# First layer's output product as three f32r products, and the second layer's attention sums turned back last in a step

### Which function is being tuned?

```python
xn = _layernorm(x)
x = x + L0_attn(xn, Wq, Wk, Wv, Wo) + L0_ffn(xn, ...)
xn = _layernorm(x)
x = x + L1_attn(xn, ...) + L1_ffn(xn, ...)

# L0_attn: 16 heads of 128, rope, causal softmax
attn = softmax(where(causal, NEG_INF, einsum('bhqd,bhkd->bhqk', q, k) * scale))
ctx = einsum('bhqk,bhkd->bhqd', attn, v).transpose(0, 2, 1, 3).reshape(b, s, H * HD)
return ctx @ Wo
# L0_ffn: 64 experts of width 96, 6 of them per token, and a shared expert

# L1_attn: 16 heads of 16, rope, a layernorm of q and k per head, degree 4
a = tril(einsum('bhnd,bhmd->bhnm', q, k) ** degree)
return (einsum('bhnm,bhmd->bhnd', a / sum(a, -1), v)) @ w_out
# L1_ffn: ternary weights, gelu, width 1024, a 4-bit rounding of the result
```

### What was edited?

In the first layer ScalarE copies the context to a high part in f32r, and VectorE makes the low part from bank 7 as its first work of the next step. The output weights are split into high and low parts once in each pair of heads, after step 4. The output product becomes `mm3`. In the second layer the "back" tasks move from the front of a step's list to its end. The probabilities and their turned copies are packed more tightly in SBUF (new offsets `QROW`, `KROW`), and a few temporary tensors share space; sizes and counts of that work stay the same.

```diff
-        1: [("back", b - 1, 3), ("hid", b, 2), ("hid", b, 3)],
-        2: [("oT", b - 1, 0), ("oT", b - 1, 1), ("hid", b, 4), ("hid", b, 5)],
-        3: [("out", b - 1, 0), ("hid", b, 6), ("hid", b, 7)],
-        4: [("back", b, 0), ("turn", b, 2, 0), ("turn", b, 2, 1), ("out", b - 1, 1), ("xT", b + 1, 0), ("xT", b + 1, 1)],
+        1: [("hid", b, 2), ("hid", b, 3), ("back", b - 1, 3)],
+        2: [("hid", b, 4), ("hid", b, 5), ("oT", b - 1, 0), ("oT", b - 1, 1)],
+        3: [("hid", b, 6), ("hid", b, 7), ("out", b - 1, 0)],
+        4: [("turn", b, 2, 0), ("turn", b, 2, 1), ("out", b - 1, 1), ("xT", b + 1, 0), ("xT", b + 1, 1), ("back", b, 0)],
...
-        7: [("back", b, 1), ("turn", b, 3, 0), ("turn", b, 3, 1), ("v", b + 1, 0)],
+        7: [("turn", b, 3, 0), ("turn", b, 3, 1), ("v", b + 1, 0), ("back", b, 1)],
...
-        10: [("back", b, 2), ("y", b, 1)],
+        10: [("y", b, 1), ("back", b, 2)],
...
# ScalarE, end of a step
-                    nc.scalar.copy(ctxT[(j - 2) % 4][:], bank(7)).then_inc(ctx_rdy, 1)
+                    nc.scalar.copy(ctxT_hi[(j - 2) % 4][:], bank(7)).then_inc(ctx_rdy, 1)
...
+                    if j == 4:
+                        act.wait_ge(wo_ld, 16 * (i + 1))
+                        nc.scalar.copy(wo_hi[:], wo[:]).then_inc(wo_high, 1)
...
# VectorE, ahead of the maxima of a step
+                if inner or 3 <= g <= STEPS + 2:
+                    dve.wait_ge(ctx_rdy, g - 2)
+                    v.tensor_tensor(ctxT_lo[(j - 3) % 4][:], bank(7), low(ctxT_hi[(j - 3) % 4][:]), ALU.subtract).then_inc(ctx_split, 1)
...
+                    if j == 4:
+                        dve.wait_ge(wo_high, i + 1)
+                        v.tensor_tensor(wo_lo[:], wo[:], low(wo_hi[:]), ALU.subtract).then_inc(wo_split, 1)
...
# TensorE, output product
-                        pe.wait_ge(ctx_rdy, g - 3)
-                        pe.wait_ge(wo_ld, 16 * (i + 1) if j >= 5 else 16 * i)
+                        pe.wait_ge(ctx_split, g - 3)
+                        pe.wait_ge(wo_split, i + 1 if j >= 5 else i)
...
-                            last = mm(bank(2, t % 2 * D, (t % 2 + 1) * D), ctxT[(j - 5 + h) % 4][:, t * P:(t + 1) * P], wo[:, h, :], start=h == 0, stop=h == 1)
+                            m, rows = (j - 5 + h) % 4, slice(t * P, (t + 1) * P)
+                            last = mm3(bank(2, t % 2 * D, (t % 2 + 1) * D), ctxT_hi[m][:, rows], ctxT_lo[m][:, rows], wo_hi[:, h, :], wo_lo[:, h, :], h == 0, h == 1)
...
# TensorE, ahead of the next product into bank 7
-                    need(pe, ctx_rdy, g - 2)
+                    need(pe, ctx_split, g - 2)
```

More of the change, by code:

```diff
@@ L61 @@
 QBANK = [0, 0, 1, 2]
+QROW = [0, 128, 384, 768]
 KBLOCK = [(0, 512), (640, 384), (1280, 256), (512, 128)]
+KROW = [0, 640, 1024, 512]
 ROUNDS = 3
@@ L91, in step_tasks @@
         rows[5], rows[6], rows[9], rows[10] = [("y", b, 0)], [("y", b, 1)], [], [("back", b, 2)]
-        rows[7], rows[8] = rows[7][:-1] + [("peak", b, 0)], [("peak", b, 1)]
+        rows[7], rows[8] = rows[7] + [("peak", b, 0)], [("peak", b, 1)]
     return [task for task in rows[s] if 0 <= task[1] < B]
@@ L225, in build @@
         wo = sb("wo", [P, 2, D])
+        wo_hi = sb("wo_hi", [P, 2, D], F32R)
+        wo_lo = sb("wo_lo", [P, 2, D], F32R)
         qr = sb("qr", [P, S])
@@ L233, in build @@
         rl = sb("rl", [P, 4])
-        pr = [sb(f"pr{n}", [P, 4 * 512]) for n in range(2)]
-        pT = sb("pT", [P, 3 * 512])
-        ctxT = [sb(f"ctxT{n}", [P, S]) for n in range(4)]
+        pr = [sb(f"pr{n}", [P, 10 * P]) for n in range(2)]
+        pT = sb("pT", [P, 10 * P])
+        ctxT_hi = [sb(f"ctxT_hi{n}", [P, S], F32R) for n in range(4)]
+        ctxT_lo = [sb(f"ctxT_lo{n}", [P, S], F32R) for n in range(4)]
         routing = ExitStack()
@@ L258, in build @@
         pos1 = sb("pos1", [P, TT, E], BF16)
-        prod = [sb(f"prod{n}", [P, TT, E]) for n in range(2)]
+        prod = [kept, probs]
         slotf = sb("slotf", [P, TOPK, TT])
@@ L281, in build @@
         grow = sb("grow", [P, GATHER_RING, D])
-        tmask = sb("tmask", [P, TPART])
-        tsign = sb("tsign", [P, TPART])
+        tmask, tsign = (w[:].rearrange("p e k n -> p (e k n)")[:, 0:TPART] for w in wgu)
         tabs = sb("tabs", [P, TPART])
@@ L338, in build @@
         score_ps, max_rdy, prob_rdy, inv_rdy, norm_rdy = (sem(n) for n in ("score_ps", "max_rdy", "prob_rdy", "inv_rdy", "norm_rdy"))
+        wo_high, wo_split, ctx_split = sem("wo_high"), sem("wo_split"), sem("ctx_split")
         pT_ps, pT_act, pT_dve, ctx_ps, ctx_rdy, out_ps, out_add = (sem(n) for n in ("pT_ps", "pT_act", "pT_dve", "ctx_ps", "ctx_rdy", "out_ps", "out_add"))
@@ L516, in attend @@
                     for qb in range(4):
-                        c, n = QBLOCK[qb]
+                        c, n = QROW[qb], QBLOCK[qb][1]
                         row = pr[(j - 1) % 2][:, c:c + n]
@@ L654, in attend @@
                         need(act, pT_ps, 3 * (g - 2))
-                        nc.scalar.activation(pr[(j - 1) % 2][:, c:c + n], ps[:, 3 * 512 + c:3 * 512 + c + n], ACT.Exp, bias=nmax[:, qb:qb + 1],
+                        nc.scalar.activation(pr[(j - 1) % 2][:, QROW[qb]:QROW[qb] + n], ps[:, 3 * 512 + c:3 * 512 + c + n], ACT.Exp, bias=nmax[:, qb:qb + 1],
                                              accum_out=lsum[:, qb:qb + 1]).then_inc(prob_rdy, 1)
@@ L676, in attend @@
                         need(act, ctx_ps, g - 2)
-                        nc.scalar.copy(pT[:, c:c + w], ps[:, 3 * 512 + c:3 * 512 + c + w]).then_inc(pT_act, 1)
+                        nc.scalar.copy(pT[:, KROW[kb]:KROW[kb] + w], ps[:, 3 * 512 + c:3 * 512 + c + w]).then_inc(pT_act, 1)
                 if experts:
@@ L1498, in attend @@
                             for qb in range(kb, 4):
-                                s = QBLOCK[qb][0] + kb * P
+                                s = QROW[qb] + kb * P
                                 o = 3 * 512 + c + (qb - kb) * P
@@ L1519, in attend @@
                             pe.wait_ge(pT_dve, g - 1)
-                        c, w = KBLOCK[kb]
+                        c, w = KROW[kb], KBLOCK[kb][1]
                         last = mm(bank(7, kb * P, S), unit_v[:, kb, hh * HD:(hh + 1) * HD], pT[:, c:c + w], start=n == 0, stop=n == 3)
```

### What does the profiler show before the change?

How to read it: one execution, slowest core, us unless ns; L and a number is a source line. 1 busy time by engine, 2 the same in 40 slices (tenths; PEclk the granted TensorE clock), 3 DMA queues, 4 the chain that set the end, 5 groups by cost and what they waited for, 6 DMA issues and landing times. The chain is left out here.

```text
span 1408.0 us, 22375 instructions
## 1 busy us (share of the span) xinstructions
PE 1225.6 (87%) x7632; PEld 916.5 (65%) x7632; DVE 906.6 (64%) x1517; ACT 662.0 (47%) x1391; POOL 706.9 (50%) x704
## 2 busy tenths in 40 slices
PE   3958869999999999999999989899975879787885
PEld 2836657777877777777777767666753555555552
DVE  5488955664664655556788876767656755647354
ACT  2432324544544445445444445566525647384552
POOL 1335854544544544545566657767833516243334
PEclk9888879999999999999999999999997879889796
DMA  7000021211221131121122113222310000000001
GB/s 243 1 1 1 2 59 53 100 65 54 82 69 49 36 115 53 48 99 36 34 84 89 37 28 67 31 38 59 41 22 0 1 0 1 1 1 1 0 2 60
DMA packets 27838, 62.17 MB, mean 44 GB/s; under 512 B 5601, under 2 KB 12258, under 8 KB 27362
## 3 DMA queue, kind: packets, MB, share of 16 engines
q1 hardware_dynamic: 18690, 38.58, 8.1%
q0 software_dynamic: 7760, 21.11, 7.0%
q10 hardware_dynamic: 1296, 1.36, 0.3%
HBM read 52.64 MB, written 8.39 MB: 43 GB/s over the span
## 5 line engine op out<-in xcount | busy, mean ns | idle before, releaser
L519 POOL TENSOR_SCALAR pr<-pr,rl 128x128 f32<-128x128 f32 (+3 forms) x256 | 221.2, 876 | 2.3 <-DVE rl L984 1.6
L655 ACT ACTIVATE pr<-ps,nmax 128x128 f32<-128x128 f32 (+3 forms) x256 | 131.9, 524 | 153.4 <-DVE nmax L969 139.1
L512 POOL TENSOR_TENSOR qs<-qs,rope_q 128x512 f32<-128x512 f32 x64 | 83.1, 1298 | 228.9 <-ACT qs L668 228.9
L1464 PE MATMUL ps<-kr,qr 128*128 128x128 f32 (+3 forms) x512 | 179.0, 473 | 0.0
L1521 PE MATMUL ps<-pT,vt 128*128 128x512 f32 (+3 forms) x512 | 157.0, 449 | 13.9 <-DVE pT L1012 12.0
L1521 PEld LDWEIGHTS ps<-pT,vt 128*128 128x128 f32 x512 | 97.4, 197 | 72.1 <-issue 36.2
L581 POOL TENSOR_SCALAR_AFFINE_SELECT sq<-sq 128x512 f32<-128x512 f32 (+1 forms) x48 | 51.3, 1068 | 176.6 <-ACT sq L723 176.6
L969 DVE TENSOR_REDUCE nmax<-ps 128x1 f32<-128x128 f32 (+3 forms) x256 | 114.6, 486 | 39.0 <-PE ps L1465 34.2
L1450 PE MATMUL ps<-wo,ctxT 128*128 128x256 f32 x512 | 129.3, 398 | 10.8 <-DVE acc L947 10.1
L979 DVE TENSOR_TENSOR qr<-ps,rope_q 128x512 f32<-128x512 f32 x64 | 44.1, 690 | 134.3 <-PE ps L1312 53.7
L688 ACT COPY ctxT<-ps 128x512 f32<-128x512 f32 x64 | 37.4, 585 | 195.3 <-PE ps L1521 195.3
(11 more groups left out here) (226 smaller groups left out, 3011.5 us busy)
## 6 DMA issues: line engine op xcount, KB each, us to landing
wgu<-in_wgu SPq DMA_DIRECT2D x32, 384.0 KB, 3.3
wraw<-in_wqkv SPq DMA_DIRECT2D x9, 768.0 KB, 4.5
wdn<-in_wdn SPq DMA_DIRECT2D x32, 192.0 KB, 3.3
expert_rows<-eo POOLq DMA_DIRECT2D x32, 128.0 KB, 3.0
acc<-in_x SPq DMA_DIRECT2D x4, 512.0 KB, 5.9
xn_rows<-xn SPq DMA_DIRECT2D x4, 512.0 KB, 3.4
wo<-in_wo SPq DMA_DIRECT2D x8, 256.0 KB, 2.6
grow<-expert_rows,slot POOLq DMA_INDIRECT x96, 3.7
```

What stands on the lines that cost most here:

```text
L512: nc.gpsimd.tensor_tensor(t[:], t[:], table[:, 1, :], ALU.mult).then_inc(crossed, 1)
L519: nc.gpsimd.tensor_scalar(row, row, rl[:, qb:qb + 1], 1.0, ALU.mult, ALU.mult).then_inc(norm_rdy, 1)
L655: nc.scalar.activation(pr[(j - 1) % 2][:, c:c + n], ps[:, 3 * 512 + c:3 * 512 + c + n], ACT.Exp, bias=nmax[:, qb:qb + 1], accum_out=lsum[: ...
L1464: mm(ps[:, 3 * 512 + c:3 * 512 + c + n], qr[:, qb * P:(qb + 1) * P], kr[:, 0:n], start=True, stop=False)
```

### How fast was the old version?

| what | value |
| --- | --- |
| time, median of 3 runs | 1411.75 us (1397.32 to 1414.88) |
| the profiled execution's own time | 1409.66 us, span 1408.0 us |
| PE busy | 1225.6 us, 87% |
| DVE busy | 906.6 us, 64% |
| POOL busy | 706.9 us, 50% |
| ACT busy | 662.0 us, 47% |
| output product in f32 (L1450) | 512 matmuls, 129.3 us busy, 24.9 us of idle ahead of their weight loads |
| copy of the context (L688, ACT) | 64, mean 585 ns |
| one low part by VectorE, 128x512 from PSUM (L1137) | two in 1.29 us |

### What was predicted before the run?

TensorE was taken to bound the first layer where the output product lies. From 1411.75 us, 10 us (16 saved, 6 given back) and the second layer's 12 us were taken off: about 1390 us, range 1371 to 1405 us.

### Faster or slower?

Faster: a run takes 0.61% less time than it did.

The changed kernel takes 1395.97 us (median of 20 runs, 1387.5 to 1402.21). The kernel before, run 20 times as well, takes 1402.53 us (1397.32 to 1414.88), less than its first three runs showed. The ratio of the two sets of runs is 0.9939, 95% interval [0.9914, 0.9963]: 0.6% or 8.6 us faster; the two medians alone are 6.6 us apart. The profiled execution has a span of 1399.2 us.

The account below looks back on a forecast made before the run.

Parts of the forecast that it names:

- TensorE bounds the first layer, and a half of the product falls from 1.73 to 1.48 us.: First layer's output product on TensorE: f32r saves 0.25 us in each of 64 halves, 16 us at most.
- The subtraction hides in the expert steps, and costs 6 us in the others.: First layer, VectorE: 64 subtractions of about 0.65 us, hidden in expert steps; 6 us given back in last pairs, routing, shared expert.
- The second layer gains 12 of 32 us of waits.: Second layer, "back" last: of 32 us of TensorE waits for copied sums and a bank, 12 us are saved.
- a division that comes later ahead of VectorE's other work: Second layer: VectorE's later division, ahead of head means and next fourth power, returns part of the wait at the round's attention.

Follow-up runs that it names:

- run 20: Not a label, part of "run 20 times": the kernel before, unchanged, measured 20 times, median 1402.53 us (1397.32 to 1414.88).

### Why the time came out as it did

The forecast was 1390 us, 22 us below the 1411.75 us of three runs. Measured were 1395.97 us against 1402.53 us, 8.6 us less by the ratio of the runs, 0.9939. That the time lies in the forecast range is in good part luck: three of the sum's terms were off by much, a fourth effect of 14 us was not in the sum, and the misses go both ways. The main cause of so small a gain is VectorE's new subtraction, which costs 20 us and takes back most of the 28 us that the rest brings. Worked out from the runs' ratios, each good to 0.2 to 0.5%:

| part | how it was measured | us |
| --- | --- | --- |
| ScalarE's loop moved by one place | the kernel before with one useless copy ahead of the loop: 0.9899 | -14 |
| three f32r products for one f32 product | 0.9797 without the subtraction, divided by 0.9899 and by 0.9962 | -9 |
| second layer's order | that order alone: 0.9962 | -5 |
| VectorE's subtraction | 0.9939 with it, 0.9797 without | +20 |

The product's row is what is left when the others are taken out, so the table adds up by its making. Three ratios stand behind it, and it is good to some 9 us only; with the 7 us that the loop's place was worth in the new kernel (below) the same working would give the product 16 us. The traces speak for 9 us (next item).

- *TensorE bounds the first layer, and a half of the product falls from 1.73 to 1.48 us.* Right for its length: 1.49 us. Wrong for its reach, 64 halves and 16 us. In the sixteen odd steps of the first layer that also hold experts' work it arrives in full, 0.6 us a step with the subtraction left out (84.96 us for six steps before, 83.20 us then), 9.4 us in all. In the steps of the shared expert VectorE sets the pace, and a shorter product brings nothing: 118.92 us for seven steps before, 118.83 us with the shorter product and no subtraction. Nor does it in steps 51 to 64, to the end of the first layer's attention: 178.11 us before, 178.31 us then.
- *The subtraction hides in the expert steps, and costs 6 us in the others.* This is the step that failed worst: 20 us were measured for it. In the expert steps it does nearly hide (83.86 us for 83.20 us in six). But it comes first in VectorE's step, ahead of the maxima. In seven shared steps, with VectorE already busy for 102 of 119 us before the change, it cost 7.4 us (126.21 us with it, 118.83 us without): 0.6 us a step for itself and, in two steps, a fallen clock as well (0.91 and 0.92). In steps 51 to 64, all with gathered rows, the traces show 182.71 us with it and 178.31 us without. At the hand-over to the second layer TensorE waited 5.1 us for the last one, which VectorE made only behind a low part of weights and a normalisation; the whole hand-over, from the last copy of the context to the second layer's first score, took 43.5 us for 39.4 us.
- *The second layer gains 12 of 32 us of waits.* The direction was right, the size was not: 5 us. The wait for the copied sums fell from 23.7 to 4.3 us, and that for the bank held by the turned sums went. Step 10 of a sequence fell from about 13.8 us to 8.2 us in each of three sequences, since a product of the feed-forward branch now fills the wait. But step 7's gain of 3.7 us came back in step 8 as 2.5 us of waiting for VectorE's fourth power (12.2 us of such waits before, 20.8 us after). The reason given for such a return, a division that comes later ahead of VectorE's other work, is not what the traces show: in the second sequence VectorE makes a fourth power of 3.3 us, the division, the head sums of 2.3 us and the next fourth power in the same order before and after, and TensorE, with its own wait gone, comes to that power sooner. In steps 1 to 3 the turned outputs came to stand behind gelus: these steps took 17.7 us in each of three sequences before, and 18.6, 21.5 and 21.6 us after, the last two at a lower clock (0.84 for 0.90). With the lists of these three steps alone put back, the kernel took 0.9879 of the time before and not 0.9939, some 8 us less, so this part of the order was a loss.
- *What the sum lacked.* The kernel before lost 5.7 to 6.1 us at each of three turns of the expert loop, where ScalarE waited 4.6 to 5.1 us for nothing that the profile can name, with three packets of instructions on a DMA queue of their own; TensorE ran dry behind it and went on for 7 us at half its clock. The change removed this without meaning to: its one copy in the first pair moves ScalarE's loop by one instruction. Two runs show that this place decides it, and neither the product nor the order of work. With the f32 product kept and one useless copy added ahead of the loop the kernel before ran 14.2 us faster, and with that first copy moved to VectorE in the new kernel the stalls came back and it ran 7 us slower.

So without the accident of placement the change would be worth next to nothing: 0.9989 [0.9958, 1.0020] was measured with the loop in its old place.

A row that could have warned me stands in the waits of ScalarE before, "issue" ahead of the exponentials, three times. I had not put the expert steps of one pair side by side; three steps of 20 us among steps of 14 are plain to see.

### What carries over to other kernels?

Trading TensorE work for VectorE work must be priced stage by stage: here the price was 0.1 us a step where VectorE had room, and 0.6 us of an instruction of 0.68 us, once a step, where VectorE paced; put as the first work of a step it also delays all that follows. Before a gain or loss of about a per cent is given to an edit, compare the traces step by step for waits that end in "issue" at a loop's turn; one useless instruction ahead of the loop on the stalled engine tells code placement from the edit. An engine that is freed of one wait reaches the next one sooner: of the 3.7 us that one step gained, 2.5 us came back in the next as a wait for VectorE. And a task that is moved behind others waits for what they wait for, as the turned outputs did behind the gelus.

### What was not expected of the hardware?

A loop's turn can cost an engine about 5 us, by the packets beside it for its own instructions, and one instruction ahead of the loop decides it. ScalarE's loop body has 268 records in the trace before and 270 after, those of semaphores and registers counted in. Begun at the 190th record it stalled at all three turns, with either length (by 3.9 to 5.4 us of waiting; the shortest, with the copy moved to VectorE, is one that the profile puts down to VectorE); begun at the 191st it never did, with either length. Three packets of instructions on a queue of their own mark each stall. This bears on the Trainium skill, "Runtime: NRT & Kernel Launch", section "Instruction fetch mechanics": an engine holds two pages of its program, and a taken branch to a place outside them has to fetch it by DMA before the engine goes on. The traces agree with the mechanism: 5.11 us of "issue" with three packets at a turn, and neither at that turn when the body lies one place further on. Where the page's edges lie was not measured.

TensorE's clock made such waits dearer: after the stall of ScalarE it was granted 0.50 for about 7 us (1.2 GHz of 2.4 GHz), behind 5 us in which it had been busy for 2.11 us.
